# A decoder stack planned task by task: every stage placed by itself, with an order of its own on each engine

### Which function is being tuned?

```python
def attend(q_in, kv_in):                      # 16 heads, d_k = 8
    q, k, v = heads(q_in @ wq), heads(kv_in @ wk), heads(kv_in @ wv)
    return softmax(q @ k.T / sqrt(8)) @ v @ wo
x = ln(x + attend(x, x))                      # block 0, 256 keys
x = ln(x + attend(x, ctx)); x = ln(x + ff(x)) # block 1, 1601 keys
x = x + attend(ln(x), ln(x))                  # block 2, 256 keys, causal
x = x + attend(ln(x), ctx); x = x + ff(ln(x)) # block 3, 1601 keys
x = ln(x + attend(x, ctx, mask))              # block 4, 1601 keys, masked
phi_q, phi_k = elu(x), elu(ctx)
x = ln(x + (phi_q @ (phi_k.T @ ctx)) / (phi_q @ phi_k.sum()))
```

### Which lines change?

The planner now places one stage at a time. A task whose first stage is placed goes into `begun` with the time at which its next stage may start; that stage then competes with the other startable stages of its engine, with rank HELD_RANK (-3) at worst for the tasks other than scores and maxima. The function returns PLAN, in the order in which first stages were placed, and ORDER, one list for each engine; each engine walks its own list. The three work banks are still filled in turn, now by the order of TensorE's list. A second `qr` or `kr` of a job may be placed when the first stage of the one before has ended, where it was when all of it had. The readiness of the values gets one semaphore for each kind and batch element, where there was one. Some estimated durations change. No operation, size, tile or buffer changes.

```diff
@@ stages
     if name == "load_ctxn":
-        return [("sp", 1.3), ("bus", 5.5), ("dma", DMA_LATENCY)]
+        return ([] if j.b else [("dve", 1.9)]) + [("sp", 1.3), ("bus", 5.5), ("dma", DMA_LATENCY)]
     if name == "nm":
-        return [("dve", 0.25 if cross else 0.02), ("pool", 1.4)]
+        return ([("dve", 0.25)] if cross else []) + [("pool", 1.25)]
     if name[:2] == "ln":
-        return [("dve", 1.0), ("pool", 1.0)]
+        return [("dve", 1.0), ("pool", 1.15)]
+HELD_RANK = -3
@@ make_plan
+    order = {e: [] for e in ("pe", "act", "dve", "pool", "sp", "bus")}
-    ring = [0.0] * WORK_BANKS
+    freed, first_end = {}, {}
-                made = [add("kr", j, quad, after=made)]
+                add("kr", j, quad, after=made + ([("begun", ("kr", j, quad - 1))] if quad else []))
-            made = [add("qr", j, quad, after=made)]
+            add("qr", j, quad, after=made + ([("begun", ("qr", j, quad - 1))] if quad else []))
@@ ready_time
         for n in range(len(work_fills(t))):
-            time = max(time, ring[n] - n * BANK_APART)
+            before_it = filled[0] + n - WORK_BANKS
+            if before_it >= 0:
+                if before_it not in freed:
+                    return None
+                time = max(time, freed[before_it] - n * BANK_APART)
...
@@ the loop
-        soonest = min(o[0] for o in options)
-        time, _, t = min((o for o in options if o[0] <= soonest + NEARLY), key=lambda o: (o[1], o[0]))
-        del waiting[t]
-        plan.append(t)
...
-        for n, (e, dur) in enumerate(stages(t)):
-            if e != "dma":
-                time = max(time, free[e])
...
-                free[e] = time + dur
+            options.append((max(time, free[stages(t)[0][0]]), rank, t, 0))
+        scores_left = [t for t in begun if t[0] == "st"]
+        for t, (n, time) in begun.items():
+            if t[0] == "st" and t != scores_left[0]:
+                continue
+            options.append((max(time, free[stages(t)[n][0]]), urgency(t) if t[0] in ("st", "mx", "mxt") else min(urgency(t), HELD_RANK), t, n))
+        soonest = min(options)
+        engine = stages(soonest[2])[soonest[3]][0]
+        time, _, t, n = min((o for o in options if stages(o[2])[o[3]][0] == engine and o[0] <= soonest[0] + NEARLY), key=lambda o: (o[1], o[0]))
...
+        order[engine].append(t)
+        time += dur
+        free[engine] = time
+        if n == 0:
+            first_end[t] = time
+        n += 1
...
+        if n < len(todo):
+            begun[t] = (n, time + HOP)
+            continue
+        done[t] = time
...
-PLAN = make_plan()
+PLAN, ORDER = make_plan()
@@ build, each engine's program (also sp, act, dve, pool)
-            for task in PLAN:
+            for task in ORDER["pe"]:
@@ build, signals
-        v_ready = Signal(sem("v_ready"), [a[1:] for a in tasks("vproj")])
+        v_ready = {(k, b): Signal(sem(f"v_ready{k}{b}"), [a[1:] for a in tasks("vproj") if kind(a[1]) == k and a[1].b == b]) for k in KEYS for b in range(B)}
```

More of the change, by code:

```diff
@@ L434, in ready_time @@
     def ready_time(t):
-        after = list(waiting[t]) if t in waiting else []
         time = 0.0
-        name, j = t[0], t[1]
         for n in range(len(work_fills(t))):
-            time = max(time, ring[n] - n * BANK_APART)
-        for x in after:
-            if x not in done:
-                return None
-            time = max(time, done[x] + HOP)
+            before_it = filled[0] + n - WORK_BANKS
[3 more added lines that the diff above has]
+                time = max(time, freed[before_it] - n * BANK_APART)
+        for x in waiting[t]:
+            if x[0] == "begun":
+                if x[1] not in first_end:
+                    return None
+                time = max(time, first_end[x[1]])
+            elif x not in done:
+                return None
+            else:
+                time = max(time, done[x] + HOP)
         for x in takes(t):
@@ L449, in ready_time @@
             time = max(time, given.get(x, 0.0))
-        engine = stages(t)[0][0]
-        return max(time, free["pe"]) if engine == "pe" else time
+        return time
     def rows_made(j, quad):
@@ L510, in make_plan @@
     exps = []
-    while waiting:
+    filled, fill_no, begun = [0], {}, {}
+    while waiting or begun:
         for k in KEYS:
@@ L525, in make_plan @@
                 if len(exps) >= 2:
+                    if exps[-2] not in done:
+                        continue
                     time = max(time, done[exps[-2]] + HOP)
@@ L539, in make_plan @@
                 rank += MX_BACK
-            options.append((time, rank, t))
-        soonest = min(o[0] for o in options)
-        time, _, t = min((o for o in options if o[0] <= soonest + NEARLY), key=lambda o: (o[1], o[0]))
-        del waiting[t]
-        plan.append(t)
[L545 to L549, removed]
-        for n, (e, dur) in enumerate(stages(t)):
-            if e != "dma":
-                time = max(time, free[e])
-                if n == 0 and len(work_fills(t)) == 2:
-                    dur += max(0.0, ring[1] - time)
-                free[e] = time + dur
-            time += dur
-            done[t] = time
-            time += HOP
@@ L559, in make_plan @@
-        for x in takes(t):
-            held.add(x)
+            options.append((max(time, free[stages(t)[0][0]]), rank, t, 0))
[6 more added lines that the diff above has]
+        engine = stages(soonest[2])[soonest[3]][0]
@@ new lines, in make_plan @@
+        time, _, t, n = min((o for o in options if stages(o[2])[o[3]][0] == engine and o[0] <= soonest[0] + NEARLY), key=lambda o: (o[1], o[0]))
+        todo = stages(t)
+        if n == 0:
+            del waiting[t]
+            plan.append(t)
+            for x in takes(t):
+                held.add(x)
+            if t[0] in ("mx", "mxt"):
+                max_queue[kind(t[1])].pop(0)
+            if t[0] == "st":
+                exp_queue.pop(0)
+                exps.append(t)
+        else:
+            del begun[t]
@@ new lines, in make_plan @@
+        dur = todo[n][1]
+        fills = len(work_fills(t))
+        if n == 0 and fills:
+            fill_no[t] = filled[0]
+            if fills == 2 and filled[0] + 1 - WORK_BANKS >= 0:
+                dur += max(0.0, freed[filled[0] + 1 - WORK_BANKS] - time)
+            filled[0] += fills
+        both = False
+        order[engine].append(t)
+        time += dur
+        free[engine] = time
+        if n == 0:
+            first_end[t] = time
+        n += 1
+        while n < len(todo) and todo[n][0] == "dma":
+            time += HOP + todo[n][1]
+            n += 1
@@ L561, in make_plan @@
+        if n < len(todo):
+            begun[t] = (n, time + HOP)
+            continue
+        done[t] = time
         for x in gives(t):
             held.discard(x)
[L563 to L568, removed]
-PLAN = make_plan()
-def tasks(*names):
-    return [t for t in PLAN if t[0] in names]
+            given[x] = time + HOP
@@ L578, in vector_steps, with tasks @@
+        for x in range(fills):
+            freed[fill_no[t] + x] = time + HOP - (0 if both else (fills - 1 - x) * dur / 2)
+    return plan, order
+PLAN, ORDER = make_plan()
+def tasks(*names, on=None):
+    return [t for t in (ORDER[on] if on else PLAN) if t[0] in names]
 def vector_steps(t):
@@ L624, in __init__ @@
         self.ready, self.free = ready, free
-        self.index = {f: n for n, f in enumerate(f for t in PLAN for f in work_fills(t))}
+        self.index = {f: n for n, f in enumerate(f for t in ORDER["pe"] for f in work_fills(t))}
     def bank(self, fill):
@@ L764, in build @@
         q_ready = Signal(sem("q_ready"), [(j, n) for j in query_jobs for n in range(2)])
-        k_ready = {k: Signal(sem(f"k_ready{k}"), [a[1:] + (x,) for a in tasks("kproj") if kind(a[1]) == k
+        k_ready = {k: Signal(sem(f"k_ready{k}"), [a[1:] + (x,) for a in tasks("kproj", on="act") if kind(a[1]) == k
                                                   for x in range(1 if masked(a[1]) else 2)]) for k in KEYS}
-        v_ready = Signal(sem("v_ready"), [a[1:] for a in tasks("vproj")])
+        v_ready = {(k, b): Signal(sem(f"v_ready{k}{b}"), [a[1:] for a in tasks("vproj") if kind(a[1]) == k and a[1].b == b]) for k in KEYS for b in range(B)}
         q_split = Signal(sem("q_split"), [(j, n) for j in query_jobs for n in ("rest", "part1", "part2")])
@@ L770, in build @@
                    for k in KEYS}
-        q_rows = Signal(sem("q_rows"), [a[1:] for a in tasks("qr")])
-        k_rows = Signal(sem("k_rows"), [a[1:] for a in tasks("kr")])
+        q_rows = Signal(sem("q_rows"), [a[1:] for a in tasks("qr", on="act")])
+        k_rows = Signal(sem("k_rows"), [a[1:] for a in tasks("kr", on="dve")])
         k_stored = Signal(sem("k_stored"), key_jobs[CROSS], 16 * 3)
@@ L775, in build @@
                     for b in range(B)]
-        quads = [a[1:] for a in tasks("nm")]
-        max_ready = Signal(sem("max_ready"), [q for q in quads if kind(q[0]) == CROSS])
```

(32 more changed lines are left out.)

### Where does the old version spend its time?

How to read it: one execution, slowest core, us unless ns; L and a number is a source line. 1 busy time by engine, 2 the same in 40 slices (tenths; PEclk the granted TensorE clock), 3 DMA queues, 4 the chain that set the end, 5 groups by cost and what they waited for, 6 DMA issues and landing times.

```text
span 727.0 us, 15940 instructions; the slowest of 8 cores (719.2 to 727.0 us)
## 1 busy us (share of the span) xinstructions
PE 634.1 (87%) x6316; PEld 290.5 (40%) x6316; DVE 525.9 (72%) x1006; ACT 478.2 (66%) x639; POOL 166.3 (23%) x343
## 2 busy tenths in 40 slices
PE   5788868989999999899898899989999999979981
PEld 3443523333354433344443344533344345423321
DVE  5585478996867667498759688668986777998704
ACT  3467614748887668668584767686885866847770
POOL 3524310605203410010110361236120220010001
PEclk9999967988999999799999999998999999987985
DMA  4228978001391200047000102851164110000000
GB/s 107 87 91 134 190 217 116 1 2 45 103 129 46 114 25 1 1 65 119 1 2 1 47 29 109 116 121 69 69 90 58 46 47 1 2 1 8 2 1 7
DMA packets 12564, 44.02 MB, mean 61 GB/s; under 512 B 1206, under 2 KB 6328, under 8 KB 12362
## 3 DMA queue, kind: packets, MB, share of 16 engines
q0 software_dynamic: 5440, 29.84, 20.9%
q1 hardware_dynamic: 6764, 12.23, 6.2%
q10 hardware_dynamic: 288, 0.95, 0.4%
HBM read 27.67 MB, written 15.04 MB: 59 GB/s over the span
## 4 chain that ended last, share of the span: by engine, by line
PE 54%; DVE 25%; ACT 10%; issue 5%; DMA 4%; POOL 1%; ACTq 0%; POOLq 0%; DVEq 0%; SPq 0%
DVE part_max L1389 18%; PE out_bank L1035 16%; PE work L1098 10%; PE score L1017 7%; PE work L1057 5%; ACT probs L1212 4%; DMA ctx_n<-in_ctxT_dram 3%; ACT qx L1231 3%; PE work L1078 2%; PE work L1073 2%; PE work L1112 1%; PE work L1133 1%; PE work L1126 1%; PE work L1167 1%; PE work L1174 1%
## 5 line engine op out<-in xcount | busy, mean ns | idle before, releaser
L1389 DVE TENSOR_REDUCE part_max<-work 128x1 f32<-128x512 f32 x576 | 363.6, 683 | 86.0 <-PE work L1098 80.2
L1212 ACT ACTIVATE probs<-score 128x1024 f32<-128x1024 f32 (+1 forms) x344 | 335.9, 1023 | 86.4 <-PE score L1017 76.4
L1098 PE MATMUL work<-kx,qx 51*128 51x512 bf16 (+4 forms) x896 | 196.5, 347 | 25.0 <-DVE part_max L1389 11.6
L1035 PE MATMUL out_bank<-probs,vx 128*9 128x256 f32 (+1 forms) x2752 | 191.3, 395 | 3.4 <-ACT probs L1212 2.8
L1017 PE MATMUL score<-qx,kx 51*128 51x256 bf16 (+3 forms) x1376 | 137.4, 288 | 8.0 <-ACT probs L1212 5.1
L1098 PEld LDWEIGHTS work<-kx,qx 51*128 51x128 bf16 (+1 forms) x896 | 54.9, 95 | 157.8 <-issue 70.2
L1035 PEld LDWEIGHTS out_bank<-probs,vx 128*9 128x9 f32 (+1 forms) x2752 | 58.7, 91 | 82.3 <-issue 41.9
L1017 PEld LDWEIGHTS score<-qx,kx 51*128 51x128 bf16 (+3 forms) x1376 | 63.1, 99 | 65.2 <-issue 22.4
L1231 ACT CAST qx<-work 3x512 bf16<-3x512 f32 x80 | 45.9, 574 | 36.4 <-PE work L1126 34.7
L1614 POOL CAST max_part<-neg_max 128x8 bf16<-128x8 f32 x40 | 8.3, 208 | 258.5 <-DVE neg_max L1399 202.3
L1392 DVE TENSOR_REDUCE neg_max<-work 128x2 f32<-128x512 f32 x64 | 41.5, 687 | 20.5 <-PE work L1098 18.4
(11 more groups left out here) (143 smaller groups left out, 534.5 us busy)
## 6 DMA issues: line engine op xcount, KB each, us to landing
kx<-k_parts POOLq DMA_DIRECT2D x12, 1200.8 KB, 16.0
k_parts<-k_part POOLq DMA_DIRECT2D x6, 1200.8 KB, 6.7
k_parts<-k_part POOLq DMA_DIRECT2D x6, 800.5 KB, 4.9
ctx_n<-in_ctxT_dram SPq DMA_DIRECT2D x5, 800.5 KB, 7.2
k_parts<-k_part POOLq DMA_DIRECT2D x6, 400.2 KB, 4.5
w_rest<-in_w_rest_dram SPq DMA_DIRECT2D x2, 930.0 KB, 12.4
phi<-in_mask_dram SPq DMA_DIRECT2D x2, 800.5 KB, 7.9
ctx_n<-in_ctx_dram SPq DMA_DIRECT2D x2, 768.0 KB
```

Of the source, the lines that this page charges most:

```text
L1035: last = nc.tensor.matmul(out_bank[HEAD_SUMS * h4:HEAD_SUMS * h4 + VW, :], vx[k, j.b][0:m, tl, 4 * quad + h4, :], probs[0:m, slot, a, pair ...
L1098: return nc.tensor.matmul(o_, qx[j.b][half, pair, 128 * i:128 * i + 128], kx[k, j.b][half, pair, at:at + n], start=j.p != CAUSAL, stop=sto ...
L1212: nc.scalar.activation(probs[0:m, n % PROB_SLOTS, :, :, :], score[n % 2][0:m], ACT.Exp).then_inc(probs_ready.sem, 1)
L1389: nc.vector.tensor_reduce(part_max[:, slot - 2, h4, i, c:c + 1], s[:], AX_X, ALU.max).then_inc(free, 1)
```

### How long did it take before?

| | before |
|---|---|
| time, median of 3 | 729.87 us |
| time of the profiled execution | 728.88 us |
| its span on the slowest core (1) | 727.0 us |
| spans of the cores | 719.2 to 727.0 us |
| mean granted TensorE clock, core 1 | 0.918 |
| PE / DVE / ACT / POOL busy | 634.1 / 525.9 / 478.2 / 166.3 us |
| chain that ended last, by engine | PE 54%, DVE 25%, ACT 10%, issue 5%, DMA 4% |
| L1389 DVE, row maxima of score blocks, x576 | 363.6 us |
| L1212 ACT, exponentials, x344 | 335.9 us |
| L1098 PE, scores for the maxima, x896 | 196.5 us |
| L1035 PE, probabilities times values, x2752 | 191.3 us |
| L1017 PE, scores for the exponentials, x1376 | 137.4 us |

### Did it help?

Slower: a run takes 1.7% more time than it did.

The changed kernel took 744.07 us (median of four runs, lowest 741.14), beside 730.53 us for the kernel before (four runs too). The ratio is 1.0169, with a 95% interval of 1.0122 to 1.0216: slower by 1.2 to 2.2%.

What follows compares the result with a forecast made beforehand. TensorE, busy for 634.06 of 727.00 us, was taken to bound the kernel. Shorter waits for VectorE, 2.9 and 6.4 us, together 9.3, gave 729.9 - 9.3 = 720.6 us; likeliest 721 us, range 706 to 738 us.

Steps and rivals of the forecast that it cites:

- TensorE bounds the kernel, and nothing is added or removed: Whole kernel: TensorE's busy 634.06 of 727.00 us stay, apart from the clock; only the idle 93 us are open.
- Of the 27.6 us that TensorE waited for VectorE, 9.3 us come back: TensorE's waits on VectorE: maxima give back 2.9 of 11.6 us, query split and layernorm 6.4 of 16.0 us.
- The clock: a few us either way, no term in the sum: TensorE's clock, 0.81 from 100 to 160 us, 0.80 from 640 to 700: its stretches may move time a few us.
- The way to the other side: a late reader of a bank stops every later fill, up to 742 us: Three work banks in strict turn: late readers add 20% to the 63 us idle between the ends, making 742 us.

Runs made afterwards that it cites:

- Two more orders from the same planner: The changed kernel with maxima put back by 2 ranks, not 1: 745.82 us (1.0143); the changed kernel with two new estimates put back: 738.74 us (1.009).

### Why was the prediction wrong?

Forecast were 721 us, in 706 to 738 us, with a chance of 0.20 for slower by over 1%; measured were 744.07 us, 1.7% slower than before. The main cause is the granted clock of TensorE: with the new orders the median core spent 152 us at half clock where it had spent 110. Its idle time did not change (94.4 and 94.9 us), nor did its 6316 matmuls; its busy time rose by 12.3 us on the slowest core, and the span by 12.2. Of the 23.5 us between forecast and measurement, 9.3 are waits that were to shrink and did not, and 11 to 13 are the clock.

- **TensorE bounds the kernel, and nothing is added or removed.** Right. But "these 634 us stay" held only "apart from what the clock does to them", and that was the whole change: 646.4 us.
- **Of the 27.6 us that TensorE waited for VectorE, 9.3 us come back.** Wrong. The wait for the query split fell from 9.6 to 5.2 us, about as forecast (40%), but 4.8 of the 6.4 us for the layernorm were one wait in the closing chain, which is as long in the changed kernel, and the wait for the maxima through the work banks rose from 11.6 to 17.3 us where it was to fall to 8.7. TensorE's idle time as a whole stayed.
- **The clock: a few us either way, no term in the sum.** This is the step that failed: its term was put at nothing, and it was worth 11 to 13 us. The trace of before had the clock at 0.81 and 0.80 in two stretches of 60 us, and its cores gave a loose price: over the eight the span grows by 0.24 us for each us at half clock, though the core with the highest clock (0.935) spans 724.1 us and another with 0.930 spans 719.2. With 0.3 us, 42 us more make 12.6 us, against 11.0 us measured between the median cores. Two more orders from the same planner, at 134 and 131 us of half clock, fall on the same line within 1.6 us.
- **The way to the other side: a late reader of a bank stops every later fill, up to 742 us.** That the time came near this is luck. The fills did wait longer (17.3 us), but other waits shrank by as much, and the 12.6 us of added idle time that were to make 742 us did not come.

That the low clock costs the time, and is not only its companion, was shown by filling TensorE's waits with 313 matmuls that nothing reads: the changed kernel's median core went from 152 to 99 us at half clock and from 736.5 to 727.2 us, and the ratio to the kernel before from 1.0169 to 1.0069. Filled waits in the kernel before, with 490 such matmuls, gave 9.8 us as well (0.989), so the gain is not special to the new order. The output of both filled kernels is not the reference's (some of the extra matmuls write beside sums that are still open, the likely reason), so they measure what the clock costs and are no remedy as they stand.

What a half clock takes is less than half of the time. The median core of the changed kernel was busy for 119.8 of its 152 us at half clock (87.3 of 110 before), and a matmul does not take twice as long: one of probabilities times values has 380 ns at full clock and 622 ns at half, one that transposes the maxima 218 and 301 ns. The Trainium skill, in "TensorE: Matmul & The Clock Gate", section "Terms", puts the penalty at the throttled time times one half; an estimate by that would be 21 us for the 42 us more. The runs show 11 to 13 us, and the measurement decides.

Why the clock falls more often was seen at one place only. There VectorE carried two layernorms ahead of maxima, TensorE waited three times for maxima, 1.68 us in 7 us, and the clock fell to 0.50 for 10.24 us. The Trainium skill, in "TensorE: Matmul & The Clock Gate", section "A second HAM failure mode: psum-queue depth-cycling" (HAM is its name for the unit that gates the clock), says of another kernel that TensorE "micro-idles between MM groups frequently enough that HAM oscillates" between the two levels. The trace agrees at this place.

The orders that the new planner gives to the other engines are worth much to its own list for TensorE: with every engine put back on TensorE's new order the kernel took 779.57 us, TensorE idle for 133.5 us. With TensorE on its old list, and orders of their own planned around it for the others, it took 753.18 us, with 107.6 us idle. So each half of the change alone costs more than both together, and mostly by waits, which the whole change does not add.

Left open: why the new planner's orders come with more time at half clock. It is not the sum of the idle time: the kernel with all engines on one order idled 39 us more than the changed one and had the same 153 us at half clock. All three of the new planner's orders that ran were slower than before (1.009, 1.0143, 1.0169), with 131, 134 and 152 us at half clock; of the old planner one order ran, so whether placing stage by stage is to blame, or the old order was a fortunate one, is not shown. That layernorms taken ahead of maxima are behind most of the added 42 us was not tried, nor were other values of HELD_RANK, the rank that favours second stages.

### What carries over to other kernels?

A static order cannot be judged by the sum of TensorE's waits alone: two orders with the same 94 us of idle time differed by 11 us through the clock. A price for the clock can be read before a change is made, from the spread of span against granted clock over the cores and executions of one kernel (here 0.22 to 0.36 us for each us at half clock); how much time at half clock a new order will bring, it does not tell. And when an order for TensorE and orders for the other engines were planned together, replacing one part alone tells little: both such mixtures were slower than either whole.

### What did the runs show of the hardware that was not expected?

Eight cores that run the same program differ in how long they run at half clock: 94 to 119 us before, 144 to 163 us after, with spans of 719.2 to 727.0 and 732.9 to 739.2 us that loosely follow it. The clock fell although TensorE never stood still for long: in the kernel before, from 30 us on, the longest single idle stretch of any core in the 7 us ahead of a fall was 2.2 us, and TensorE was busy for 4.0 to 6.4 of these 7 us. And extra matmuls in TensorE's waits made an already busy kernel faster by 1.1% (0.989, 0.9842 to 0.9938), although 490 of them were added.
